# Keys before queries, with the PSUM copies split between ScalarE and VectorE, ahead of an attention

## The edit

The scaling, the remainders and the turns take the keys ahead of the queries. ScalarE loads its table and copies x's turned tiles and `wox` before the high parts, and then copies the turned keys instead of the turned queries; VectorE copies the turned queries, and makes `vaug` and x's statistics behind them. The three waits of TensorE before the first score become waits in `scores` (by group) and in `values`.

```diff
@@ ScalarE
-            act.wait_ge(qk_scaled, 1)
-            nc.scalar.activation(q_pair[:, :, 0:2, :], doubled(qk_f[:, 0:TILES * H, :]), ACT.Copy).then_inc(q_high, 1)
-            act.wait_ge(qk_scaled, 2)
-            nc.scalar.activation(k_pair[:, :, 0:SLOTS:2, :], doubled(qk_f[:, TILES * H:2 * TILES * H, :]), ACT.Copy).then_inc(k_high, 1)
+            nc.scalar.preload_act_table_set(TANH_EXP)
             for k in range(2):
                 act.wait_ge(x_turned, k + 1)
                 nc.scalar.activation(xT[:, 512 * k:512 * k + 512], bank[:, k, :], ACT.Copy).then_inc(xT_ready, 1)
             act.wait_ge(wox_mm, 1)
             nc.scalar.activation(wox[:].rearrange("p g n -> p (g n)"), bank[:, 6, :], ACT.Copy).then_inc(wox_ready, 1)
-            nc.scalar.preload_act_table_set(TANH_EXP)
+
+            act.wait_ge(qk_scaled, 1)
+            nc.scalar.activation(k_pair[:, :, 0:SLOTS:2, :], doubled(qk_f[:, TILES * H:2 * TILES * H, :]), ACT.Copy).then_inc(k_high, 1)
+            act.wait_ge(qk_scaled, 2)
+            nc.scalar.activation(q_pair[:, :, 0:2, :], doubled(qk_f[:, 0:TILES * H, :]), ACT.Copy).then_inc(q_high, 1)
             for g in range(NG):
-                act.wait_ge(q_turned, g + 1)
-                nc.scalar.activation(qS[:, g, :], bank[:, NG + g, :].bitcast(F16), ACT.Copy).then_inc(qT_ready, 1)
+                act.wait_ge(k_turned, g + 1)
+                nc.scalar.activation(kS[:, g, :], bank[:, g, :].bitcast(F16), ACT.Copy).then_inc(kT_ready, 1)
@@ VectorE
-            for a in (0, 1):
+            for a in (1, 0):
                 V.scalar_tensor_tensor(q_f[:, a * n:a * n + n, :], ...).then_inc(qk_scaled, 1)
+            vec.wait_ge(qk_scaled, 2)
+            vec.wait_ge(k_high, 1)
+            V.tensor_tensor(k_pair[:, :, 1:SLOTS:2, :], doubled(q_f[:, n:2 * n, :]), k_pair[:, :, 0:SLOTS:2, :], ALU.subtract).then_inc(k_low, 1)
+            vec.wait_ge(q_high, 1)
+            V.tensor_tensor(q_pair[:, :, 2:SLOTS, :], doubled(q_f[:, 0:n, :]), q_pair[:, :, 0:2, :], ALU.subtract).then_inc(q_low, 1)
+            for g in range(NG):
+                vec.wait_ge(q_turned, g + 1)
+                V.tensor_copy(qS[:, g, :], bank[:, NG + g, :].bitcast(F16)).then_inc(qT_ready, 1)
             vec.wait_ge(zeros, 2)
             V.tensor_tensor(vaug..., ALU.mult).then_inc(vaug_ready, 1)
-            vec.wait_ge(qk_scaled, 2)
-            vec.wait_ge(q_high, 1)
-            V.tensor_tensor(q_pair[:, :, 2:SLOTS, :], ...).then_inc(q_low, 1)
-            vec.wait_ge(k_high, 1)
-            V.tensor_tensor(k_pair[:, :, 1:SLOTS:2, :], ...).then_inc(k_low, 1)
...
-            for g in range(NG):
-                vec.wait_ge(k_turned, g + 1)
-                V.tensor_copy(kS[:, g, :], bank[:, g, :].bitcast(F16)).then_inc(kT_ready, 1)
@@ TensorE
-            for pair, low, base, signal in ((q_pair, q_low, NG, q_turned), (k_pair, k_low, 0, k_turned)):
+            for pair, low, base, signal in ((k_pair, k_low, 0, k_turned), (q_pair, q_low, NG, q_turned)):
@@ scores(w)
+                if k == 0 and bp == 0:
+                    pe.wait_ge(kT_ready, max(g + 1, 2 * min(w, 1) + 2))
+                    pe.wait_ge(qT_ready, g + 1)
@@ values(q)
+                if q == 0:
+                    pe.wait_ge(qT_ready, NG)
+                    pe.wait_ge(vaug_ready, 1)
@@ before the first scores
-            pe.wait_ge(kT_ready, NG)
-            pe.wait_ge(qT_ready, NG)
-            pe.wait_ge(vaug_ready, 1)
```

More of the change, by code:

```diff
@@ L936, in _ @@
                             hn_g[:, 2 * n:3 * n].unsqueeze(2).to_broadcast([P, TILES * H, HD]), ALU.mult).then_inc(vaug_ready, 1)
-            vec.wait_ge(qk_scaled, 2)
-            vec.wait_ge(q_high, 1)
-            V.tensor_tensor(q_pair[:, :, 2:SLOTS, :], doubled(q_f[:, 0:n, :]), q_pair[:, :, 0:2, :], ALU.subtract).then_inc(q_low, 1)
-            vec.wait_ge(k_high, 1)
-            V.tensor_tensor(k_pair[:, :, 1:SLOTS:2, :], doubled(q_f[:, n:2 * n, :]), k_pair[:, :, 0:SLOTS:2, :], ALU.subtract).then_inc(k_low, 1)
             vec.wait_ge(ld_xtb, 64)
```

## What the kernel has to compute

```python
# x: (4, 256, 128); 16 heads of 8; four blocks one behind the other
xm = expmap0(layer_norm(logmap0(x)) * (1 + sc_msa) + sh_msa)      # block 1, shifts and scales from cond
q, k, v = (_to_heads(plin(xm, w, b)) for w, b in ((w_q, b_q), (w_k, b_k), (w_v, b_v)))
qt, kt, vt = (logmap0(q), logmap0(k), logmap0(v))
scores = jnp.einsum('bhqd,bhkd->bhqk', qt, kt) / math.sqrt(HD)
attn = jax.nn.softmax(scores, axis=-1)
out_h = expmap0(jnp.einsum('bhqk,bhkd->bhqd', attn, vt))
...
x = x + causal_attention(block1)                             # block 2
x = x + ffn(lstm(x, cond))                                   # blocks 3 and 4, 256 steps in order
```

## Where the time went without the edit

| | us |
|---|---|
| median of the runs (lowest to highest) | 605.9 (604.86 to 606.87) |
| the profiled execution's own time | 606.4 |
| its span in the trace | 604.6 |
| TensorE matmul, busy | 419.0 |
| VectorE, busy | 379.9 |
| ScalarE, busy | 238.2 |

### Profiler output for the unedited kernel

How to read it: one execution, slowest core, us unless ns; L and a number is a source line. 1 busy time by engine, 2 the same in 40 slices (tenths; PEclk the granted TensorE clock), 3 DMA queues, 4 the chain that set the end, 5 groups by cost and what they waited for, 6 DMA issues and landing times.

```text
span 604.6 us, 16158 instructions
## 1 busy us (share of the span) xinstructions
PE 419.0 (69%) x6261; PEld 324.2 (54%) x6261; DVE 379.9 (63%) x2221; ACT 238.2 (39%) x928; POOL 20.5 (3%) x31
## 2 busy tenths in 40 slices
PE   3453866687655987995367676776867674897996
PEld 2233644475544755874345454554655463676774
DVE  8888248258777656467755766667666766444442
ACT  1247866425334344234233333343343333332332
POOL 8021000000000000000000000000000000000000
PEclk9577886587555555555555555555555555556555
DMA  7300000000000000000000000000000000000000
GB/s 192 84 0 1 3 3 1 1 1 2 1 2 2 3 1 2 1 3 1 2 2 2 2 3 2 2 2 2 2 2 3 1 3 2 7 5 6 10 6 9
DMA packets 8824, 5.71 MB, mean 9 GB/s; under 512 B 1988, under 2 KB 8236, under 8 KB 8748
## 3 DMA queue, kind: packets, MB, share of 16 engines
q1 hardware_dynamic: 7564, 3.77, 2.5%
q10 hardware_dynamic: 1184, 0.92, 0.5%
HBM read 4.15 MB, written 0.52 MB: 8 GB/s over the span
## 4 chain that ended last, share of the span: by engine, by line
PE 38%; DVE 36%; ACT 19%; issue 7%; DMA 1%; ACTq 0%; DVEq 0%
PE bank L1704 15%; ACT h_fac L790 7%; DVE h_off L1342 5%; DVE pr L1335 5%; ACT gates L788 5%; PE bank L1531 5%; DVE gates L1338 4%; DVE h_fac L1336 3%; DVE mx L1275 2%; PE bank L1604 2%; PE bank L1499 2%; PE bank L1442 2%; PE bank L1506 1%; ACT ta L777 1%; PE bank L1569 1%
## 5 line engine op out<-in xcount | busy, mean ns | idle before, releaser
L1704 PE MATMUL bank<-h_off,wha 128*128 128x4 f16 x1020 | 68.8, 172 | 117.1 <-DVE h_off L1342 112.3
L1704 PEld LDWEIGHTS bank<-h_off,wha 128*128 128x128 f16 x1020 | 51.7, 109 | 172.3 <-DVE h_off L1342 168.4
L788 ACT ACTIVATE gates<-bank 128x16 f32<-128x16 f32 x256 | 47.1, 184 | 167.4 <-PE bank L1704 166.6
L1335 DVE SCALAR_TENSOR_TENSOR pr<-gates 128x8 f32<-128x8 f32 x256 | 42.4, 166 | 89.9 <-ACT gates L788 88.4
L790 ACT ACTIVATE h_fac<-gates 128x4 f32<-128x4 f32 x256 | 53.1, 207 | 113.5 <-DVE gates L1338 113.5
L1342 DVE TENSOR_TENSOR h_off<-h_fac 128x4 f16<-128x4 f32 x256 | 43.2, 169 | 63.9 <-ACT h_fac L790 63.5
L1704 PE MATMUL bank<-h_low,wha 128*128 128x4 f16 x1020 | 63.6, 167 | 0.0
L1704 PE MATMUL bank<-h_off,whb 128*128 128x4 f16 x1020 | 62.7, 166 | 0.0
L1344 DVE TENSOR_TENSOR_SCAN h_low<-h_fac,h_off 128x12 f16<-128x12 f32 x256 | 46.6, 182 | 8.7
L1531 PE MATMUL bank<-kT,qz 32*128 32x32 f32 (+7 forms) x256 | 51.1, 530 | 0.8 <-ACT kT L754 0.8
L1704 PEld LDWEIGHTS bank<-h_low,wha 128*128 128x128 f16 x1020 | 47.0, 105 | 0.0
(11 more groups left out here) (285 smaller groups left out, 731.0 us busy)
## 6 DMA issues: line engine op xcount, KB each, us to landing
x_tm<-in_x ACTq DMA_DIRECT2D x1, 512.0 KB, 5.2
x_tb<-in_x SPq DMA_DIRECT2D x4, 128.0 KB, 2.7
wf<-in_L_cond_w_f SPq DMA_DIRECT2D x2, 256.0 KB, 3.3
out_y<-tb SPq DMA_DIRECT2D x7, 64.0 KB, 2.0
ada_w<-in_L_cond_w_ada SPq DMA_DIRECT2D x1, 384.0 KB
ada_b<-in_L_cond_b_ada ACTq DMA_DIRECT2D x1, 384.0 KB, 5.8
w1s<-in_L_ffn_w SPq DMA_DIRECT2D x1, 256.0 KB
w2s<-in_L_ffn_w SPq DMA_DIRECT2D x1, 256.0 KB
```

What stands on the lines that cost most here:

```text
L788: nc.scalar.activation(gates[:, k, 0:GW], src, ACT.Tanh, scale=1.0 / A_SCALE).then_inc(gates_act, 1)
L1335: V.scalar_tensor_tensor(pr[:, k, :], gates[:, k, B:3 * B], 1.0, gates[:, k, 3 * B:5 * B], ALU.add, ALU.mult).then_inc(p_ready, 1)
L1704: ins = T.matmul(acc[:, g * B:(g + 1) * B], w[:, g, :], h, start=False, stop=True, skip_group_check=True)
```

## Timing with the edit

Change in run time: -0.45%.

The changed kernel takes 602.96 us (median of five runs, 602.71 to 604.75) against 605.98 for the kernel before in the same comparison: a ratio of 0.9955, 95% interval 0.9937 to 0.9974. Ratios and intervals are given here as they were recorded, and need not equal the quotient of two medians. The profiled execution took 602.71 us, with a span of 600.9.

The account below looks back on a forecast made before the run. Until the first scores the kernel was taken as one chain through VectorE, ScalarE and TensorE, so an earlier first score shifts everything later: 605.9 - 3.4 = 602.5. It predicted 602.6 us, 8 times in 10 between 600.9 and 604.5.

Parts of the forecast that it names:

- The chain to the first score: VectorE, ScalarE and TensorE up to the first score: it starts at about 54.95 us, 3.45 earlier, bound by the turns.
- The table behind the copies: VectorE's value table, moved behind the query copies, ends near 57.5 us; first value matmuls at 57.9 barely miss waiting.
- The statistics and the ones column: After the value table: they end near 60.9 us, ahead of the first output copy, which waits for two value blocks.
- That everything later shifts as a whole: All work after the first score should move earlier by the same amount: 605.9 - 3.4 = 602.5 us.
- The way to slower: TensorE's clock falls for half of sixteen value blocks: 6.4 us lost against 3.4 gained, 608.9; chance of slower 0.04.

## Review

### Why the prediction was right, point by point

The forecast was 602.6 us, 3.3 below the 605.9 of before; 602.96 was measured, 3.0 below.

**The main cause is that the first score starts earlier, 55.06 us instead of 58.42, because VectorE makes the value table and x's statistics behind the remainders and the copies, and TensorE does not wait for all of them before it begins.** With only the three waits for all copies and the table put back ahead of the first score, the changed kernel took 605.82 us, its first score at 57.78, and no gain clear of the noise was left (ratio to the kernel before 0.9997, 0.9978 to 1.0015). The kernel before with the waits by group, and ScalarE's earlier table load and copies, but with the table and the statistics still ahead, took 604.96 us: the moves and the waits need each other. With only the queries put first again it took 603.16 us: which of the two is turned first, and which engine copies which, is worth 0.26 us at the first score.

**The chain to the first score was right to 0.3 us.** The forecast had the key turns from 49.65, both turns end at 54.93 and the score start at 54.95; the trace has 49.78, 55.12 and 55.06 (the ends of matmuls are modelled). Counted from ScalarE's first high part, which began 0.18 us earlier in this trace, the score came at 10.04 instead of the forecast's 9.75 (54.95 - 45.20): the first remainder took 2.58 us instead of 2.28. The score is bound by the turns, as forecast: the copies keep pace with them.

**The table behind the copies does not hold the values.** It was to end near 57.5 and the first values to start at 57.9. It ended at 57.44 and they started at 57.81. That the margin came out as forecast was luck: VectorE's query copies ended at 56.30 instead of 55.9, and the table took 1.22 us instead of 1.62. The statistics and the ones column, forecast to end near 60.9, ended at 60.75, and the first output copy, forecast to come after them, followed at 60.79 with no idle time: the value blocks ran faster than in the rows of before, which used up that margin.

**That everything later shifts as a whole was the weak step.** The lead was 3.36 us at the first score, 4.63 at the second output copy, 1.43 at the first recurrent step and 3.70 at the end. The first value block ran at the higher clock level (1.08 us instead of 1.94); from the first feed-forward's norms to the start of the second attention the granted clock was 0.67 instead of 0.84, and the same work took 24.33 us instead of 21.31; in a stretch of the last feed-forward it was 0.77 instead of 0.53, and 8.37 us instead of 10.75. In this execution the three changes of the lead sum to +0.3 us (1.27 - 3.20 + 2.27), so the total came out near the earlier start alone, and that was luck. It need not have: the changed kernel with the key remainder computed three times, which put its first score 5.5 us later, took a median of only 606.39, and one with the table back ahead of the remainders, its first score 1.4 us later by the same count, took 602.87.

The traces side by side, all in us; the first score is counted from ScalarE's first high part, the leads are those of the profiled executions over that of the kernel before:

| kernel | first score later than changed kernel's | median time | lead at second output copy | at first recurrent step | at the end |
|---|---|---|---|---|---|
| changed kernel | 0 | 602.96 | 4.6 | 1.4 | 3.7 |
| queries first again | 0.26 | 603.16 | 4.0 | 4.0 | 3.9 |
| table alone put back | 1.41 | 602.87 | 3.4 | 0.1 | 2.4 |
| before, with waits by group alone | 1.98 | 604.96 | 0.9 | 0.8 | 0.8 |
| gathered waits put back | 2.70 | 605.82 | 0.7 | 0.6 | 0.6 |
| before | 3.18 | 605.98 | 0 | 0 | 0 |
| key remainder computed twice | 3.40 | 606.43 | -0.1 | -3.4 | -1.2 |
| key remainder computed three times | 5.48 | 606.39 | -2.0 | -2.0 | -2.0 |

Six of the eight medians lie within 0.2 us of 602.96 plus the second column. The table put back lies 1.5 below that sum and the key remainder computed three times 2.0. That the clock accounts for these two is argued from the traces, not shown: a trace is one execution, and no run held the clock fixed.

**The way to slower, a lower clock in half of the value blocks, did not come.** The value blocks gained: the lead grew by 1.27 us between the first score and the second output copy. The mechanism was named rightly but put in the wrong place: the loss of 3.2 us to the clock came in the feed-forward's norms and the second attention's start. There it comes in two pieces. The changed kernel, the one with the key remainder computed twice and the one with the table back lost both, 3.2 to 3.3 us, and got 2.2 to 2.3 back by the end; the kernel before with the waits by group alone, 2.17 us ahead at the norms, lost only the second piece, 1.4; the other three lost less than 0.1. What decides which pieces an execution loses is not shown.

The Trainium skill's page "TensorE: Matmul & The Clock Gate", Part 1, describes a gate with a low and a high level that activity releases, and says that the same kernel gets a different number of slow matmuls from run to run. The traces agree on the two levels (granted clock 0.50 from 151 to 535 us in both kernels, 1.00 from 60 to 75 us in the changed one) and on the variation (602.51 to 609.80 us in ten executions of the kernel with the key remainder computed twice).

### What to carry to other kernels

Look at what an in-order engine does ahead of the operation that opens the next stage, and at waits that gather more than that operation reads: here two pieces of work that nobody needed yet, and one gathered wait, cost 3.2 us at the first score. The waits alone gave 1.2 of it, and the moves with the gathered waits left in place 0.5: do both. Undo the parts one by one before crediting the part that gives the change its name. Where the gain is smaller than what TensorE's clock adds or takes in a single execution, read it at the first instruction that it moves, and take the median of many runs for the end.

### What the runs showed of the hardware

One kernel's time varies with the mean granted clock of its execution. Ten executions of the kernel with the key remainder computed twice ran from 602.51 us at a mean clock of 0.573 to 609.80 at 0.556, with no other difference between them on record, a spread more than twice the gain of this change. The tie is not always so close: with it computed three times, executions took 606.14 us at 0.564 and 608.42 at 0.566. Copies of the same turned tiles from PSUM (128 x 1024, float16) took 2.48 us for four in a row on VectorE and 3.77 on ScalarE, 0.62 and 0.94 for each (single records, which overlap, are 0.68 and 1.03). The value table took 1.62 us at 47 us and 1.22 at 56 us, on the same engine with the same operands; GpSimd and ScalarE were at work beside it at 47 us. At 56 us GpSimd was idle, and ScalarE was busy in the changed kernel and idle in the one with the gathered waits, with 1.22 us in both, which tells against ScalarE; what slowed it was not tested.
